# A transformer layer with a stencil step over 32 items: residual by transposes, no loop, reordered setup, new slots, and a tail program of its own

### What is the reference?

```python
# B=32 items, S=256 tokens, D=256, 16 heads of 16, D_FF=1024, all float32
emb = silu(sin_emb(timestep)) @ W_ada + b_ada; scale, shift = split(emb)
x = ln(src) * (1 + scale) + shift
q, k, v = x @ Wq + bq, x @ Wk + bk, x @ Wv + bv          # 16 heads each
scores = q @ k.T / 4 + attention_bias                     # bias: 16 x 256 x 256 per item
probs = softmax(where(src_mask, -inf, scores))
x = x + (probs @ v) @ Wo + bo                             # the residual
h = ln(x) * g2 + beta2
x = x + gelu2(h @ W1 + b1) @ W2 + b2                      # gelu2(a) = a * sigmoid(1.702 a)
# second layer, on the 256 x 256 field f = x of each item
df = -(grad(A0*f, 1) + grad(A1*f, 2)) + 0.5 * (grad2(B0*f, 1) + grad2(B1*f, 2)
     + grad(grad(B2*f, 2), 1) + grad(grad(B2*f, 1), 2))   # one-sided at the edges
out = maximum(f + df * dt, 0)
```

### Which lines change?

The residual x is added by four float32 transposes of `xTf` (now two buffers) in place of eight matmuls of the split pair with `ident_r`. The loop is written out, and the waits on computed register values with it. In the prologue the loads come in another order, the scatter of q and k into `Qs` and `Ks` is issued ahead of the W2, grid and stencil loads and half of its first part from ScalarE's queue, the zeroing of `Ks` moves from GpSimd to VectorE, and the folding of beta2 and g2 into b1 and W1 moves into item 0; the splits of W1, W2 and the stencils move partly from VectorE to ScalarE and GpSimd. Nearly all slots change by some steps. Behind the last scores each engine has a `tail` for items 30 and 31.

```diff
-AT_POOL = {"power1": 0, "mask": 25, "power2": 16, "x2b": 30, "one_plus_tanh": [20, 20, 26, 28],
+AT_POOL = {"power1": 0, "mask": 18, "power2": 15, "x2b": 28, "one_plus_tanh": [20, 24, 26, 27],
...
-AT_PE = {"x.T": 7, "qk": [17, 28], "v": 7, "rec.T": 3, "rec spread": 4, "wo": 11, "h.T": 16,
-         "ffn1": [18, 19, 23, 26], "ffn2": [28, 32, 33, 33], "stencil": 14}
-AT_ACT = {"x.T": 11, "qk": [16, 29], "rec.T": 0, "rec spread": 1, "h.T": 14, "x": 0, "h": 13,
+AT_PE = {"x.T": 13, "qk": [18, 28], "v": 8, "rec.T": 3, "rec spread": 6, "wo": 11, "h.T": 16,
+         "ffn1": [18, 19, 22, 26], "ffn2": [28, 33, 33, 35], "stencil": 14}
+AT_ACT = {"x.T": 12, "qk": [15, 28], "rec.T": 0, "rec spread": 5, "h.T": 13, "x": 1, "h": 13,
...
-AT_DVE = {"norm1": 0, "x split": 15, "qk split": [19, 29], "v": 6, "rec": 1, "context": 4, "x2": 13, "h split": 16,
+AT_DVE = {"norm1": 1, "x split": 13, "qk split": [19, 30], "v": 7, "rec": 0, "context": 6, "x2": 12, "h split": 15,
...
-            with eng.Fori(1, B // 2 - 1) as j:
+            for j in range(1, B // 2 - 1):
                 body(j, 0, **FULL)
                 body(j, 1, **FULL)
             body(B // 2 - 1, 0, **FULL)
             body(B // 2 - 1, 1, att=True, nxt=False, post=True, sten=True)
-            body(B // 2, 0, att=False, nxt=False, post=True, sten=True)
-            body(B // 2, 1, att=False, nxt=False, post=False, sten=True)
+            tail(2 * (B // 2) - 1)
...
+                sp.wait_ge(s_zero, 3)
+                sp.wait_ge(s_qhl, 1)
+                scatter(sp, 0, (0,))
                 sp.wait_ge(s_cur, 1)
                 load_bias(0, 1)
+                sp.wait_ge(s_xn, 2)
+                load_src(1)
+                load_weight(3)
+                sp.wait_ge(s_qhl, 2)
+                scatter(sp, 1, (0, 1))
                 for q, into in enumerate(w2_raw):
...
                             for c in range(NC):
-                                for a in (0, 1):
-                                    last = mm(M0[:, t, c * P:(c + 1) * P], xT[:, 1 - par, a, c, t * P:(t + 1) * P],
-                                              ident_r[:], start=False, stop=(c == NC - 1 and a == 1))
+                                last = mm(M0[:, t, c * P:(c + 1) * P], xTf[:, 1 - par, c, t * P:(t + 1) * P],
+                                          ident[:], start=False, stop=(c == NC - 1), is_transpose=True)
...
+        tail_ffn = (M0, M1, pS[0], pS[1])
+        tail_f2 = (pT[1][:, 0], pT[0][:, 0])
...
+                for f in range(NF // 2):
+                    act.wait_ge(s_f1, L * 4 + f + 1)
...
+                    for m in range(2):
+                        act.activation(tail_th[f][:, m], tail_ffn[f][:, m], ACT.Tanh, scale=GELU / 2,
+                                       bias=b1s[:, 2 * f + m:2 * f + m + 1]).then_inc(s_tanh, 1)
+                    act.wait_ge(s_tanh, L * 8 + 2 * f + 2)
+                    act.activation(tail_th[f], tail_th[f], ident_f, bias=one[:]).then_inc(s_th1, 1)
...
+                dve.tensor_tensor(u2_31, x3_31[:], gB0, ALU.mult).then_inc(s_u2, 1)
+                dve.tensor_tensor(u1_31, x3_31[:], gA0, ALU.mult).then_inc(s_a0f, 1)
+                dve.tensor_tensor(b2_31, x3_31[:], gB2, ALU.mult).then_inc(s_b2f, 1)
+                u1_sums(L, u1_31, b2_31)
+                dve.wait_ge(s_u2h, 1)
+                dve.tensor_tensor(u2hl_31[:, 1], u2_31, u2hl_31[:, 0].bitcast(F32), ALU.subtract).then_inc(s_u2l, 1)
+                edge_sums(L, x3_31, u1_31, tt_31)
```

More of the change, by code:

```diff
@@ L91, in build @@
         half = sb("half", [P, NT])
+        one = sb("one", [P, 1])
         emb = sb("emb", [P, 4, B])
@@ L223, in run, with scatter @@
             body(B // 2 - 1, 1, att=True, nxt=False, post=True, sten=True)
-            body(B // 2, 0, att=False, nxt=False, post=True, sten=True)
-            body(B // 2, 1, att=False, nxt=False, post=False, sten=True)
+            tail(2 * (B // 2) - 1)
+        def scatter(eng, c, halves):
+            for s in halves:
+                for r in range(PARTS):
+                    for w, high_low in ((0, (0, 1, 0)), (1, (0, 0, 1))):
+                        rows = slice(ROWS * s + HD * r, ROWS * s + HD * (r + 1))
+                        into = Qs[rows, 4 * c:4 * c + 4, :] if w == 0 else Ks[rows, 8 * c + s:8 * c + 8:2, :]
+                        eng.dma_start(into.bitcast(F32), qk[64 * s:64 * s + 64, high_low[r], w, :].bitcast(F32))\
+                           .then_inc(scat[c], 16)
+        tail_th = (th[:, 0], th[:, 1], bias[:, 0, 0], bias[:, 0, 1])
+        tail_ffn = (M0, M1, pS[0], pS[1])
+        tail_f2 = (pT[1][:, 0], pT[0][:, 0])
+        tail_st = (pS[0][:, 0], pS[1][:, 0])
+        b2_30, pR_30, pL_30, pC_30 = (Pb[:, k] for k in range(4))
+        u1hl_30, u2hl_31, u1hl_31 = xT[:, 0], xT[:, 1], hT
+        x3_31 = x2b
+        u1_31, u2_31, b2_31, pR_31, pL_31, pC_31, tt_31, z_31 = (PT[:, k] for k in range(8))
+        ring = PT[:].rearrange("p a t s -> p (a t s)")
+        w1_raw = ring[:, 2048:4096].rearrange("p (k n) -> p k n", k=NC)
+        sel_raw = ring[0:2 * H, 1536:1536 + NC * P]
         def now(at, h, post, sten, i):
@@ L271, in load_bias @@
                 for t in range(NT):
-                    rows = (fside[i] if isinstance(i, int) else
-                            fside[bass.ds(i, 1)].rearrange("o h q k -> (o h) q k"))
-                    part = rows[8 * c + e:8 * c + 8:2, t * P:(t + 1) * P, :].rearrange("h p k -> p h k")
+                    part = fside[i][8 * c + e:8 * c + 8:2, t * P:(t + 1) * P, :].rearrange("h p k -> p h k")
                     sp.dma_start(bias[:, n % 2, :, t, :], part).then_inc(ld_bias[n], 16)
[L277 to L285, removed]
             def prologue():
@@ L342, in body @@
                 for h in range(2 * H):
-                    if nxt and h == AT_SP["src"] and not (isinstance(i, int) and i + 2 >= B):
-                        by_itself(sp, (s_xn, (i + 2) * 2))
+                    if nxt and h == AT_SP["src"] and not (i + 2 >= B):
+                        sp.wait_ge(s_xn, (i + 2) * 2)
                         load_src(i + 2)
                     if nxt and h == AT_SP["mask"]:
-                        by_itself(sp, (s_mneg, i + 1))
+                        sp.wait_ge(s_mneg, i + 1)
                         load_mask(i + 1)
@@ L370, in mask_values @@
             def mask_values(i, par):
[L372 to L375, removed]
+                pool.wait_ge(ld_mask, i * 16 + 16)
+                if i >= 2:
+                    pool.wait_ge(s_S, (i - 1) * H)
                 pool.tensor_scalar(mneg[:, par], mask_w[:].bitcast(U8), NEG, 1.0, ALU.mult, ALU.mult).then_inc(s_mneg, 1)
             def power(mv, ve, rs, nm, s_mv, s_ve, s_rs, s_nm, s_used, i):
[L380 to L383, removed]
+                pool.wait_ge(s_mv, (i + 1) * 2)
+                if i > 0:
+                    pool.wait_ge(s_used, i * 2)
                 pool.tensor_scalar(ve[:], mv[:, :, 1], EPS, 1.0, ALU.add, ALU.mult).then_inc(s_ve, 1)
@@ L393, in prologue @@
                 pool.memset(half[:], -0.5).then_inc(s_id, 1)
+                pool.memset(one[:], 1.0)
                 pool.wait_ge(s_id, 2)
@@ L405, in body @@
                 b, d = i - 1, i - 2
-                first = isinstance(b, int) and b == 0
-                dfirst = isinstance(d, int) and d == 0
+                first = b == 0
+                dfirst = d == 0
+                i_zero = i == 0
                 u_in, t_in = u1[:, :, 1:S - 1], tt[:, :, 1:S - 1]
                 for h in range(2 * H):
+                    if i_zero and h in (18, 20, 22, 24):
+                        q = (h - 18) // 2
+                        pool.wait_ge(s_w2hi, q + 1)
+                        pool.tensor_tensor(w2_hl[:, 1, 2 * q:2 * q + 2], w2_raw[q][:],
+                                           w2_hl[:, 0, 2 * q:2 * q + 2].bitcast(F32), ALU.subtract).then_inc(s_w2, 1)
                     if nxt and h == AT_POOL["power1"]:
@@ L466, in body, with tail @@
                         pool.tensor_tensor(t_in, t_in, pC[:, :, 1:S - 1], ALU.add).then_inc(s_tt, 1)
-            run(pool, prologue, body)
+            def tail(L):
+                d = L - 1
+                mul, add, sub = ALU.mult, ALU.add, ALU.subtract
+                power(mv2, ve2, rs2, nm2, s_mv2, s_ve2, s_rs2, s_nm2, s_hn, L)
+                pool.wait_ge(s_x3, d + 1)
+                pool.wait_ge(s_x2, (L + 1) * 2)
+                for t in range(NT):
+                    pool.tensor_tensor(x2b[:, t], x2[:, t], b2_row[:], add).then_inc(s_x2b, 1)
+                pool.wait_ge(s_T, (L + 1) * H)
+                pool.wait_ge(s_ulo, (d + 1) * 2)
+                pool.tensor_tensor(pR_30, x3[:], gR, mul).then_inc(s_pRL, 1)
+                pool.tensor_tensor(pL_30, x3[:], gL, mul).then_inc(s_pRL, 1)
+                pool.wait_ge(s_pRL, (d + 1) * 2)
+                pool.wait_ge(s_zf, d)
+                t_in = tt[:, :, 1:S - 1]
```

(139 more changed lines are left out.)

301 lines of the change are left out of this document (225 added, 76 removed).

### What does the profiler show before the change?

The page is one execution under the profiler, slowest core; times in us unless marked ns, Lnnn a source line. Parts: engine busy times, 40 slices in busy tenths (PEclk is TensorE's granted clock), DMA queues, the critical chain, the costliest instruction groups (busy, mean ns, idle before and its releaser), DMA issues. The chain is left out here.

```text
span 1459.2 us, 40007 instructions
## 1 busy us (share of the span) xinstructions
PE 1345.6 (92%) x11312; PEld 1188.1 (81%) x11312; DVE 1030.5 (71%) x3787; ACT 1071.6 (73%) x3236; POOL 877.1 (60%) x1002
## 2 busy tenths in 40 slices
PE   3679999999999999999999999999999999999973
PEld 3568888888888888888888888888888888888863
DVE  5667777777777777777777777777777777777642
ACT  1567877877787777778778777777877778787731
POOL 2006665766666566665666666566666656666566
PEclk8889999999999999999999999999999999999987
DMA  8355654545555455556555455655556565544500
GB/s 250 111 149 138 177 147 148 144 136 157 145 174 146 154 144 131 157 145 173 147 156 142 132 157 147 169 147 158 140 132 158 151 162 153 154 138 133 145 8 14
DMA packets 231014, 210.45 MB, mean 144 GB/s; under 512 B 29536, under 2 KB 230400, under 8 KB 230912
## 3 DMA queue, kind: packets, MB, share of 16 engines
q1 hardware_dynamic: 230912, 209.47, 52.0%
HBM read 150.68 MB, written 8.39 MB: 109 GB/s over the span
## 5 line engine op out<-in xcount | busy, mean ns | idle before, releaser
L749 ACT ACTIVATE Pb<-bias,nmax 128x256 f32<-128x256 f32 x1024 | 510.6, 503 | 165.8 <-DVE nmax L969 143.8
L969 DVE CUSTOM_DVE_ANT_0 bias<-pS,bias 128x256 f32<-128x256 f32 x1024 | 388.9, 419 | 98.8 <-PE pS L511 70.7
L521 PE MATMUL pT<-ident,Pb 128*128 128x128 f32 x2048 | 310.6, 274 | 7.8 <-DVE PT L850 3.3
L511 PE MATMUL pS<-Ks,Qs 128*128 128x256 f32 x1024 | 303.4, 378 | 0.0
L521 PEld LDWEIGHTS pT<-ident,Pb 128*128 128x128 f32 x2048 | 236.8, 141 | 15.0 <-ACT PT L724 5.2
L478 PE MATMUL M<-hT,w_hl 128*128 128x256 f32 x1536 | 211.0, 287 | 2.7 <-DVE hT L1028 2.1
L511 PEld LDWEIGHTS pS<-Ks,Qs 128*128 128x128 f32 x1024 | 199.5, 195 | 15.8
L509 PE MATMUL pS<-mneg,ident_b 128*128 128x512 bf16 x512 | 198.8, 388 | 13.6 <-DMA Ks<-qk 9.7
L478 PE MATMUL M<-w_hl,g_hl 128*128 128x256 f32 x1536 | 203.5, 285 | 4.8 <-POOL g_hl L430 4.7
L724 ACT ACTIVATE PT<-pT 128x512 f32<-128x512 f32 x352 | 205.0, 582 | 0.0
L749 ACT ACTIVATION_READ_ACCUMULATOR Pb<-bias,nmax 128x1 f32 x1024 | 197.6, 193 | 0.0
(11 more groups left out here) (137 smaller groups left out, 2344.5 us busy)
## 6 DMA issues: line engine op xcount, KB each, us to landing
bias<-fside SPq DMA_DIRECT2D x256, 512.0 KB, 4.7
Qs<-qk SPq DMA_DIRECT2D x384, 64.0 KB, 2.7
Ks<-qk SPq DMA_DIRECT2D x384, 64.0 KB, 2.7
src<-x SPq DMA_DIRECT2D x32, 256.0 KB, 4.9
out<-u SPq DMA_DIRECT2D x32, 256.0 KB, 5.0
mask_w<-mask SPq DMA_DIRECT2D x32, 64.0 KB, 4.5
PT<-W SPq DMA_DIRECT2D x1, 1024.0 KB, 10.6
grids<-B_grid SPq DMA_DIRECT2D x3, 256.0 KB, 6.1
```

The lines of the kernel that those rows point to most:

```text
L511: last = mm(pS[n % 2][:, t, :], Qs[:, hd // 2, t * P:(t + 1) * P], Ks[:, hd, :], start=False, stop=(t == NT - 1))
L521: last = nc.tensor.transpose(pT[n % 2][:, k, t * P:(t + 1) * P], Pb[:, n % P_RING, t, k * P:(k + 1) * P], ident[:])
L749: act.activation(Pb[:, n % P_RING, t], bias[:, n // GROUP % 2, n % GROUP, t], ACT.Exp, scale=-1.0, bias=nmax[:, n, t:t + 1], accum_out=sum ...
L969: dve.tensor_tensor_reduce(out=bias[:, n // GROUP % 2, n % GROUP, t], in0=pS[n % 2][:, t], in1=bias[:, n // GROUP % 2, n % GROUP, t], scal ...
```

### How fast was the old version?

| what | value |
|---|---|
| profiled execution, its own time | 1461.07 us |
| its span | 1459.2 us |
| TensorE (PE) busy | 1345.6 us (92%) |
| ScalarE (ACT) / VectorE (DVE) / GpSimd (POOL) busy | 73% / 71% / 60% |
| PE busy in 0 to 40 us, granted clock | 13.60 us, 0.86 |
| PE busy in 40 to 75 us | 26.14 us, 0.92 |
| PE busy in 210 to 1380 us | 474.66 + 658.89 = 1133.55 us, 1.00 |
| PE busy in 1400 to 1459 us | 13.52 + 12.10 + 3.78 = 29.40 us, 0.64 to 0.88 |
| a 128x512 product of x3 with a grid on POOL (L448) | 1.27 us |
| a 128x512 step of x3 on DVE (L1044) | 0.68 us |

### What happened to the run time?

Run time went down by 4.5%.

The kernel after takes 1397.11 us (median of four runs, 1396.76 to 1397.45) against 1463.51 us: a ratio of 0.9545 with a 95% interval of 0.9525 to 0.9564, 66.4 us less. The forecast was 1401 us, and its sum is nearly met; its terms are not, and their errors cancel.

A forecast was written before the change was run, and what follows sets the result against it. TensorE was taken to bound the steady part. Residual 26, slots 14, first score 9, item 0 2 and tail 12 us summed to 63 us: 1464 - 63 = 1401 us, range 1380 to 1424.

The forecast's parts named there:

- the residual: Steady part, TensorE: eight matmuls become four transposes, so an item loses about 0.83 us, over 32 items 26 us.
- the opening: Ahead of the steady part: first score 9 us sooner through an earlier scatter into Ks, and 2 us gained in item 0.
- the slots: Steady part: moved slots shorten TensorE's waits, chiefly for the second norm; half of 36 us idle, less some loss: 14 us.
- the end: From the last score to the end: 12 us together, x3 some 10 us sooner and the stencil chain 2 us shorter.
- The written-out loop: Steady part: unrolling should cost nothing, as TensorE's waits show no loop boundary.
- The strongest way to the other side: Every engine's straight program fetched anew: stall of 2.5 us per item, 75 us in all, leaves 1476 us; slower 0.04.
- its first number: Opening: first score, at 40.45 us before, comes 9 us sooner; scatter into Ks issued earlier over two queues, W1 work moved away.
- the moved splits: Item 0: splits carried on ScalarE and GpSimd instead of VectorE, about even, with 2 us gained.
- x3 of the last item: Tail: x3 some 10 us sooner through four PSUM slots for ffn1, gelu steps off GpSimd and faster products on VectorE.
- the chain of some twenty VectorE steps: Tail behind x3: the stencil chain holds some twenty VectorE steps in series, so it gains only 2 us.

### Why the prediction came near, and which of its steps missed

**Main cause.** TensorE bounds the kernel between the first and the last score, and an item now costs it 41.17 us instead of 42.47: 38.2 of the 63.5 us between the two traces (66.4 us between the medians). Another 20.3 us come from the end and 4.9 us from ahead of item 2. That the sum of the forecast, 63 us, agrees with this is luck: the residual was counted 11.5 us too high and the opening 6 us, the slots 5.6 us too low and the end 8 us, and a gain of the written-out program was not in it. Within an item, the new slots give 0.60 us (put alone into the kernel before they took it from 1462.9 to 1443.3 us), and the transposed residual 0.46 us (with the eight matmuls put back alone, the kernel after went from 1397.1 to 1411.6 us). The last 0.24 us come from writing the loop out, with its register waits gone, together with the separate buffers that the kernel after has.

**The residual was mis-sized.** The forecast gave 26 us for it, 0.83 us for an item; it is worth 14.5 us, 0.46 us for an item. The step that failed read the cost of a group from its own start to the start of the next one: 0.59 us for four residual matmuls, 0.35 us for four transposes. In these traces that reading is off where float32r matmuls follow float32 work, as it was in both places. Before, then after:

```profile
729.59 1.03 PE L632 MATMUL M<-wo_w,x 128*128 128x256 f32 x4
730.26 0.75 PE L635 MATMUL M<-ident_r,xT 128*128 128x128 f32 x4
...
706.69 1.03 PE L671 MATMUL M<-wo_w,x 128*128 128x256 f32 x4
707.56 0.38 PE L673 MATMUL M<-ident,xTf 128*128 128x128 f32 x2
```

The Wo product is not split; its matmuls are float32, and each stands as two records. Four records last 1.03 us in both traces and follow each other every 0.22 us. But the first of the residual matmuls, which are float32r, is recorded as starting 0.03 us behind the last of them, and the second 0.25 us behind the first, where the others follow at 0.11 us. So 0.19 us of the 0.59 us belong to the Wo product. The four transposes taken as the price are followed by float32r matmuls as well, and 0.35 us is too little for them: at 0.11 us each they are 0.44 us. Taken over the whole Wo stage, where such shifts cancel but for 0.05 us, it fell from 2.57 to 2.17 us for an item: 0.84 us of residual became 0.44 us. The other 0.06 us go with a shorter wait for the second norm, 0.07 us for an item. The price of a small group has to be read from the stage around it.

**The slots were mis-sized the other way.** The forecast gave 14 us for shorter waits in the steady part. The slot tables alone brought 19.6 us, and putting the old ones back cost 22.6 us. The mechanism agrees with what was forecast: TensorE waited 1.0 us in nearly every item for the second norm, several of whose steps moved one slot earlier, and with the new tables alone it waits 0.4 us. Those 0.6 us are the size of the gain, but no run moved these steps alone. For the steady part 40 us were forecast and 38.2 measured.

**The written-out loop was held to be free; alone it is not.** Alone in the kernel before it made 1469.3 us of 1463.9. The items become uneven, VectorE waits 9.4 us for bias loads where it had waited 0.2 us, and TensorE waits 5.0 us for the transposed reciprocals where it had waited 0.2 us. The strongest way to the other side named this direction, at 2.5 us for an item, a price that no run shows; the measured size is 0.27 us. With the old tables in the kernel after the uneven items are back, from 41.58 to 42.6 us; with the new ones 28 of the 29 items from item 2 on take 41.09 to 41.17 us, and one takes 41.91. In the kernel after, the written-out program stands beside separate buffers. The two together gain 0.24 us for an item with the new tables, and about 0.17 us with the old ones if the residual is worth the same there. What the written-out program alone does beside these buffers was not measured. Why loads land later is not settled either: 1.5 MB of code are fetched instead of 0.3 MB, but no run took the fetch away alone.

**The opening met its first number and missed its gain.** The first score came 9.8 us sooner, 9 us being forecast. But item 0 was forecast 2 us shorter and became 7.1 us longer, 33.8 to 41.0 us, so that item 1 starts only 2.7 us sooner. The step that failed counted the moved splits and left out the moved loads and what the slots do to item 0. W2, grids and stencils, which used to be fetched while TensorE waited anyway, now are issued ahead of the bias of group 2 of item 0: that is issued at 46.57 us, is waited for until 56.08 us, and VectorE stands 4.2 us. With the seven grid and stencil loads behind that bias load item 0 took 38.1 us and the kernel 1392.8 instead of 1397.1 us. The load then landed 5.1 us sooner, 3.1 us of it by an earlier issue and 2.0 us by a shorter way to its landing. By the Trainium skill, "DMA: Bandwidth & Descriptors", section "Queues, rings and completion order", each DMA engine consumes descriptors in ring order; the trace agrees in that the load takes longer behind the others, 9.5 us from issue to the end of this wait, against 4.8 us as the median of the bias loads.

So the seven loads account for 2.9 of the 7.1 us; W2 was not moved. The new slot tables alone, in the kernel before, made item 0 2.0 us longer (35.8 us) and item 1 3.2 us shorter (43.8 us). The rest stays open. Candidates in the trace are the bias of W1 on TensorE, which holds the fourth score back from 34.3 to 38.0 us, a wait of 1.4 us for the source of item 1, one of 2.2 us for its transposed x, and the granted clock, 0.86 in item 0 where it was 0.91 before; they were not tried.

**The end was underestimated.** Of 12 us forecast, 20.3 came between the traces, and with the old end put back the kernel took 18.4 us more. x3 of the last item came 12.8 us sooner (10 forecast). The four PSUM slots, the gelu steps off GpSimd and the faster steps of VectorE came together and were not taken apart. A part that was not in the forecast is the granted clock. The first FFN product of the last item, 48 matmuls, before and after:

```profile
1415.23 7.51 PE L478 MATMUL M<-hT,w_hl 128*128 128x256 f32 x36 [1.41 <-DVE hT L1028]
...
1366.36 4.44 PE L516 MATMUL M<-hT,w_hl 128*128 128x256 f32 x24 [1.96 <-DVE hT L1320]
1370.64 2.99 PE L516 MATMUL pS<-hT,w_hl 128*128 128x256 f32 x24
```

Before, TensorE had waited 4.3 us for GpSimd until 1409.2 us; the granted clock was 0.50, the lower level of 1.2 GHz, in 1409 to 1415 us and 0.60 in 1415 to 1423 us. After, TensorE waited 1.8 and 2.0 us ahead of the product; the clock was 0.66 in 1366 to 1371 us and 1.00 in 1371 to 1375 us. The product took 9.8 us, a wait of 0.6 us for VectorE included, and takes 7.3 us.

The stretch behind it shrank from 21.6 to 14.1 us where 2 us were forecast; the step that failed held the chain of some twenty VectorE steps to be nearly as long as the one it replaced. Before, most of its time went into twelve GpSimd steps of 1.08 to 1.28 us, from 1438.3 to 1454.3 us. The timeline after, from x3 to the sums before the last store:

```profile
1382.05 0.69 DVE L1364 TENSOR_TENSOR PT<-x2b,grids 128x512 f32<-128x512 f32 x1
...
1386.12 1.82 PE L774 MATMUL pS<-xT,sten_w 128*128 128x256 f32 x8 [4.56 <-DVE xT L1369]
...
1388.15 1.97 PE L774 MATMUL pS<-hT,sten_w 128*128 128x256 f32 x8 [0.21 <-DVE hT L1376]
...
1390.53 0.69 DVE L1385 TENSOR_TENSOR PT<-PT 128x508 f32<-128x508 f32 x1
1391.26 0.42 DVE L1349 TENSOR_TENSOR PT<-pS,PT 128x256 f32<-128x256 f32 x1
```

VectorE does the same stretch from 1382.05 to 1391.22 us, 9.2 us for 16.0, and both halves of the stencil product run underneath.

### What carries over to other kernels?

Where one engine bounds the steady part, read its few waits per turn and look at the slots of the chain that it waits for: new slot tables, with which a wait of 1.0 us in nearly every item fell to 0.4 us, were worth more than replacing eight matmuls by four transposes. Read the price of a small group of matmuls from the whole stage in which it stands, not from its own start to the next one. A first result that comes sooner is worth only what the start of the second item shows, where loads that were moved out of the idle opening can stand ahead of one that someone waits for. The end of a kernel has engines standing idle, and there the fastest engine for each step counts, not the one that had room in the steady part.

### What did the runs show of the hardware that was not expected?

- The written-out program was 0.44% slower than the loop (1.0044, 1.0029 to 1.0058), with items from 42.47 to 43.23 us where the loop had 42.40 to 42.60.
- At a granted clock of 1.00, float32r matmuls of 128x256 follow each other every 0.12 us and those of 128x128 every 0.11 us, float32 transposes of 128x128 every 0.11 us. A float32 matmul of 128x256 stands as two records 0.22 us apart, so it takes 0.43 us.
- The first float32r matmul behind float32 work is recorded as starting 0.03 us behind it, and the second 0.20 to 0.25 us behind the first. So the time to the start of the next group is too short for the float32 group and too long for the float32r group.
- Eight float32r matmuls of 128x128 with an identity cost 0.84 us in their stage, the four float32 transposes that replace them 0.44 us.
